# Sums of the queries' fourth powers on TensorE: one form of the operands in all steps instead of two

## The chip, the cores and the metric

The kernel runs on one core of a Trainium2 chip. The metric is the device time of one execution in microseconds; the times given are medians of several runs of the same program. The core has five engines with queues of their own that work side by side and wait for one another at semaphores: TensorE (PE in the profile, its weight loads PEld), VectorE (DVE), ScalarE (ACT), GpSimd (POOL) and SyncE (SP, which issues most DMAs).

## The reference

One layer of a vision tower on four batches of 4096 tokens with 256 channels. First a tokenizer (a Fourier transform over patches of 16 time steps, folded with its weights into one product), then an attention that is linear in the tokens, then a mixture of eight experts of which each token uses two.

The attention is what matters here:

```
q2 = q * q;  q2s = sum(q2, channels)
q2 = l2_normalize(q2 / (q2s + EPS_DIV), axis=channels)
kv = einsum('bnc,bnd->bcd', k2, v)
t2 = einsum('bnc,bcd->bnd', q2, kv) / sqrt(N)
attn = v + t2
```

Normalising `q2` by its own length cancels the division by `q2s`. What is left is one number per token: the root of the sum of the fourth powers of its 256 query channels. The change is about how this sum is formed.

## The kernel before, in words

Tokens are worked in 128 tiles of 128 (`ALL = 128`), 32 to a batch. The first phase is one loop of 181 steps (`STEPS`), which every engine runs through in the order of its own block of code. In step `s` the tokenizer embeds tile `s` (`embed`, 24 matmuls), older tiles go through normalisation, keys and the sums over keys (`turn`, `keys`, `add_kx`), and with `u = s - LEAD`, `LEAD = 40`, tile `u` goes through attention (`product_1`, `product_2`), and still older ones through the second normalisation and the router (`turn_2`, `route`, `ranks`). The tokenizer ends after step 127, so the steps from 128 on have less for TensorE to do. The order on each engine is the order in which the code is written; nothing reorders it. After the loop a second phase runs the experts over 142 blocks of 256 rows.

Queries are worked for groups `G` of four tiles, 32 groups in all:

- ScalarE squares them from PSUM (`squares`, line 871) and squares again into `q4`, a tile of 2 x 512 columns of 32-bit data (`fourth_powers`, line 880). `q4` is one buffer, written again for each group.
- For `G < LATE_NORMS`, VectorE adds the two halves into `q4s` (`sum_q4`, line 1214), ScalarE rounds that to the reduced 32-bit type F32R as `q4_hi` (`q4_high`, line 887), and VectorE forms the rest `q4_lo` (`q4_low`, line 1218).
- TensorE sums over the channels, which lie on the partitions, by a product with two columns of ones (`sum_norms`). The data are the stationary operand, so each matmul loads 128 x 128 of them and streams 2 columns. For `G < LATE_NORMS` it takes 8 matmuls of F32R data (lines 578 and 579: four tiles, high and low part). For the others it takes 8 matmuls of plain 32-bit data straight from `q4` (line 576: four tiles, two halves).
- `root_norms` (ScalarE, line 900) takes the root, `scales_of_queries` (VectorE, line 1265) the reciprocal.

`LATE_NORMS = (ALL - LEAD) // 4 + 1 = 23`: groups 0 to 22 go the first way, groups 23 to 31 the second. `sum_norms(G)` is the last thing that TensorE does in step `LEAD + 4G - 1`, behind `turn`; what stands behind it is the `embed` of the next step. For `G` = 0, 8, 16 and 24, the first groups of a batch, it also waits until VectorE has made that batch's matrix `m_at` (lines 1238 and 1241). VectorE's two instructions and ScalarE's one stand in the step before (`s % 4 == 2`).

The helper `three` (lines 285 to 287) issues most of the other matmuls: each product of split operands as three matmuls, high by high, low by high, high by low. Lines 285 to 287 therefore appear for many tiles, and the tile's name tells which product it is: `w_tok` is the tokenizer.

Of the kernel before, what the change touches and what calls it, by code (L numbers as in the profile page):

```python
# [23 lines left out]
ALL = B * TILES  # L24
# [23 lines left out]
LEAD = TILES + 8  # L48
# [1 line left out]
STEPS = ALL + LEAD + 13  # L50
SETS = [(0, NBLOCKS // 2), (NBLOCKS // 2, NBLOCKS // 2)]
LATE_COUNT = STEPS - 4
LATE_NORMS = (ALL - LEAD) // 4 + 1
YR = 6
SETUP_LOADS = 17
PIECES = 16
# [5 lines left out]
def build(nc, a, out):  # L62
    ctx = ExitStack()
    with ctx:
# [432 lines left out]
        def _(pe):  # L497
# [66 lines left out]
            def sum_norms(G):  # L564
                if G >= LATE_NORMS:
                    pe.wait_ge(q4_made, G + 1)
                else:
                    pe.wait_ge(q4_split, G + 1)
                pe.wait_ge(q2_made, G + 1)
                if G % CHUNKS == 0:  # L570
                    pe.wait_ge(m_ready, G // CHUNKS + 1)
                for t in range(4):
                    o = s4_at[:, 2 * t:2 * t + 2]
                    if G >= LATE_NORMS:
                        for c in range(DC):
                            mm = pe.matmul(o, q4[:, c, t * P:t * P + P], ones32[:, :], start=c == 0, stop=c == DC - 1)
                        continue
                    pe.matmul(o, q4_hi[:, t * P:t * P + P], ones_r[:, :], start=True, stop=False)
                    mm = pe.matmul(o, q4_lo[:, t * P:t * P + P], ones_r[:, :], start=False, stop=True)
                mm.then_inc(s4_made, 1)  # L580
# [211 lines left out]
        def _(act):  # L792
# [80 lines left out]

            def fourth_powers(G):
                act.wait_ge(q2_made, G + 1)
                if G >= 1:
                    act.wait_ge(q4_summed, min(G, LATE_NORMS))
                if G > LATE_NORMS:
                    act.wait_ge(s4_made, G)
                act.activation(q4[:].rearrange("p c t -> p (c t)"), q2[:, G % 2].rearrange("p c t -> p (c t)"), ACT.Square)\  # L880
                   .then_inc(q4_made, 1)

            def q4_high(G):
                act.wait_ge(q4_summed, G + 1)
                if G >= 1:
                    act.wait_ge(s4_made, G)
                act.activation(q4_hi[:], q4s[:], ACT.Copy).then_inc(q4_hi_made, 1)
# [103 lines left out]
            for s in range(STEPS):  # L991
# [43 lines left out]
                if s % 4 == 1 and 0 <= u + 3 < ALL:  # L1035
                    squares((u + 3) // 4)
                    fourth_powers((u + 3) // 4)
                if s % 4 == 2 and 0 <= (u + 2) // 4 < LATE_NORMS:
                    q4_high((u + 2) // 4)
# [8 lines left out]
        def _(dve):  # L1048
# [119 lines left out]
            def xn_low(t):  # L1168
                dve.wait_ge(xn_hi_made, t + 1)
                dve.tensor_tensor(xn_lo[:, t % 4, :], xn32[:, t % 2, :], xn_hi[:, t % 4, :], ALU.subtract)\  # L1170
                   .then_inc(xn_lo_made, 1)
# [40 lines left out]
            def sum_q4(G):  # L1212
                dve.wait_ge(q4_made, G + 1)
                dve.tensor_tensor(q4s[:], q4[:, 0, :], q4[:, 1, :], ALU.add).then_inc(q4_summed, 1)
# [231 lines left out]
            for s in range(STEPS):  # L1446
# [20 lines left out]
                if 0 <= s - 4 < ALL:  # L1467
                    xn_low(s - 4)
                if s % 4 == 2 and 0 <= (u + 2) // 4 < LATE_NORMS:
                    sum_q4((u + 2) // 4)  # L1470
# [188 lines left out]
```

## Time and profile before

| | us |
|---|---|
| median of 3 runs | 1624.76 (1623.08 to 1626.66) |
| the profiled execution, own time | 1628.66 |
| its span in the trace | 1626.8 |
| TensorE busy | 1486.4 (91%) |
| VectorE busy | 1176.0 (72%) |
| ScalarE busy | 1088.9 (67%) |
| GpSimd busy | 770.4 (47%) |

The span holds three stretches: the steps with the tokenizer (up to about 866 us; the changed groups lie in 216 to 866), the steps after it with a hand-over (866 to 1083 us), and the experts (from 1083 us). The page's row of TensorE reads 9 tenths or more in nearly all slices of the first and third stretch, and 8 and less between slices 22 and 27. Matmuls are pipelined: the duration of one in the trace is its latency, and several overlap. How much of TensorE an instruction takes is therefore read from the distance between starts, not from the duration.

### The profile page before, as it was taken

What the parts mean: (1) busy time and instruction counts of PE and PEld (TensorE: products, weight loads), DVE (VectorE), ACT (ScalarE), POOL (GpSimd) and SP (SyncE); (2) the same over time, 40 slices, a digit from 0 to 9 for tenths busy, and PEclk for the clock granted to TensorE, in tenths of its full rate; (3) what the DMA queues carried; (4) which work ended last, traced back from release to release, by engine and by line L of the source; (5) the groups of instructions that cost most, each with busy time, mean ns of one, the idle gap of its engine ahead of it and who ended that gap; (6) DMA issues with size and microseconds to landing.
All of it is one profiled execution on the core that took longest, in us unless ns stands there. A gap on an engine that the chain in (4) does not pass through costs nothing. (4 is left out here: it accounts for less than half of the span.)

```text
span 1626.8 us, 45210 instructions
## 1 busy us (share of the span) xinstructions
PE 1486.4 (91%) x13581; PEld 1315.4 (81%) x13581; DVE 1176.0 (72%) x4004; ACT 1088.9 (67%) x2697; POOL 770.4 (47%) x720
## 2 busy tenths in 40 slices
PE   7899999999999999999998888528999999989985
PEld 6899989898988998889987666417899998777764
DVE  6577657788878788887877777637888886555552
ACT  1588857787777877777778565526788875444442
POOL 0075101143333433433434444544565667888887
PEclk9999999999999999999999898758999999999997
DMA  3555422243333333333322533264455557888886
GB/s 113 189 164 155 147 80 84 74 123 116 111 106 117 110 117 116 119 104 112 118 73 86 193 99 100 79 198 125 142 164 167 158 168 139 142 134 143 141 137 88
DMA packets 149256, 205.32 MB, mean 126 GB/s; under 512 B 20064, under 2 KB 116704, under 8 KB 148512
## 3 DMA queue, kind: packets, MB, share of 16 engines
q1 hardware_dynamic: 109472, 131.10, 27.4%
q0 software_dynamic: 39552, 71.34, 19.2%
q8 instruction: 120, 1.97, 0.5%
q14 instruction: 112, 0.92, 0.2%
HBM read 105.29 MB, written 97.07 MB: 124 GB/s over the span
## 5 line engine op out<-in xcount | busy, mean ns | idle before, releaser
L1570 POOL DMA_INDIRECT out<-y_all,row_at x284 | 374.2, 1318 | 171.3 <-DVE y_all L1424 80.7
L1557 POOL DMA_INDIRECT xs_rows<-xrow,slot_u x256 | 252.6, 987 | 252.7 <-DVE slot_u L1312 176.3
L285 PE MATMUL bank<-w_tok,x_hi 128*128 128x256 f32 x1024 | 304.5, 297 | 5.5 <-DVEq L275 3.2
L286 PE MATMUL bank<-w_tok,x_lo 128*128 128x256 f32 x1024 | 291.3, 285 | 0.0
L287 PE MATMUL bank<-w_tok,x_hi 128*128 128x256 f32 x1024 | 290.9, 284 | 0.0
L1534 POOL TENSOR_TENSOR k4acc<-k4acc,k 128x256 f32<-128x256 f32 x124 | 98.0, 790 | 346.0 <-ACT k L834 341.6
L938 ACT ACTIVATE g_all<-bank,col 128x256 f32<-128x256 f32 x284 | 119.2, 471 | 136.7 <-PE bank L287 136.7
L285 PEld LDWEIGHTS bank<-w_tok,x_hi 128*128 128x128 f32 x1024 | 197.8, 193 | 9.7 <-issue 4.5
L286 PEld LDWEIGHTS bank<-w_tok,x_lo 128*128 128x128 f32 x1024 | 198.1, 193 | 0.6
L287 PEld LDWEIGHTS bank<-w_tok,x_hi 128*128 128x128 f32 x1024 | 197.7, 193 | 0.0
L285 PE MATMUL bank<-xT_all,w 128*128 128x256 f16 x568 | 157.4, 277 | 11.0 <-issue 8.8
L285 PE MATMUL bank<-w,g_hi_all 128*128 x568 | 156.0, 275 | 8.1 <-DVE g_lo_all L1398 8.1
L286 PE MATMUL bank<-xT_all,w 128*128 128x256 f16 x568 | 157.5, 277 | 0.0
L287 PE MATMUL bank<-xT_all,w 128*128 128x256 f16 x568 | 157.0, 276 | 0.0
L287 PE MATMUL bank<-w,g_hi_all 128*128 x568 | 156.1, 275 | 0.0
L286 PE MATMUL bank<-w,g_lo_all 128*128 x568 | 156.0, 275 | 0.0
L699 PE MATMUL bank<-ident,xg_all 128*128 128x128 f16 x1136 | 89.0, 223 | 41.0 <-DMA xg_all<-xs_rows 40.4
L699 PEld LDWEIGHTS bank<-ident,xg_all 128*128 128x128 f16 x1136 | 75.0, 100 | 51.8 <-issue 43.7
L819 ACT ACTIVATE xn<-h_a,norm_by,rstd 128x255 f32<-128x255 f32 x128 | 76.3, 596 | 57.0 <-DVE norm_by L1160 57.0
L849 ACT ACTIVATE h_a<-bank 128x256 f32<-128x256 f32 x128 | 47.8, 373 | 89.2 <-PE bank L287 84.4
L1186 DVE BATCH_NORM_STATS2 st<-h_a 128x6 f32<-128x256 f32 x128 | 54.1, 422 | 73.8 <-ACT h_a L849 73.8
L1398 DVE TENSOR_TENSOR g_lo_all<-g_all,g_hi_all 128x512 f16<-128x512 f32 x142 | 98.6, 694 | 10.9 <-issue 0.4
(220 smaller groups left out, 4648.2 us busy)
## 6 DMA issues: line engine op xcount, KB each, us to landing
xg_all<-xs_rows SPq DMA_DIRECT2D x142, 260.0 KB
x_raw<-x_in SPq DMA_DIRECT2D x128, 288.0 KB, 2.9
h_rows<-h_a SPq DMA_DIRECT2D x128, 128.0 KB, 1.7
h_b<-h_rows SPq DMA_DIRECT2D x128, 128.0 KB, 2.7
xs_rows<-xnT SPq DMA_DIRECT2D x18, 260.0 KB, 2.8
out<-y_all,row_at POOLq DMA_INDIRECT x284
xrow<-w_in SPq DMA_DIRECT2D x16, 256.0 KB, 3.5
w<-xrow SPq DMA_DIRECT2D x32, 128.0 KB, 3.0
```

Of the source, the lines that this page charges most:

```text
L285: eng.matmul(o, hi, w_hi, start=first, stop=False, skip_group_check=free)
L286: eng.matmul(o, lo, w_hi, start=False, stop=False, skip_group_check=free)
L287: return eng.matmul(o, hi, w_lo, start=False, stop=last, skip_group_check=free)
L699: mm = pe.transpose(o[:, x * BLOCK + hh * P:x * BLOCK + hh * P + P], xg[n % UC][:, hh, x * P:x * P + P], ident16[:, :])
L819: act.activation(xn32[:, t % 2, 0:D - 1], h_a[:, t % HA, 0:D - 1], ACT.Identity, scale=rstd[:, t % 4:t % 4 + 1], bias=norm_by[:, t % 4:t % ...
L849: act.activation(h_a[:, g % HA, :], half(0, 0), ACT.Copy).then_inc(h_kept, 1)
L938: ins = act.activation(g32[n % UC][:, f * BLOCK:f * BLOCK + BLOCK], half(1 + n % 2, f), ACT.Gelu, scale=1.0 / WS, bias=col_1[:, ds(e, 1), ...
L1186: dve.bn_stats(st[:, g % 4, :], h_a[:, g % HA, :])
L1398: dve.tensor_tensor(g_lo[s], g32[s], g_hi[s], ALU.subtract).then_inc(g_split, 1)
L1534: pool.tensor_tensor(k4acc[:, p, :], k4acc[:, p, :], k4[:, t % 2, :], ALU.add).then_inc(k4_added, 1)
L1557: pool.indirect_dma_start(xs_rows[x], bass.IndirectOffsetOnAxis(slot_u[:, t // 4 % 2, t % 4, x:x + 1], 0), xrow[:, t % RING, :].bitcast(F3 ...
L1570: pool.indirect_dma_start(out, bass.IndirectOffsetOnAxis(row_at[:, r, hh:hh + 1], 0), y[r][:, hh * D:hh * D + D], None, compute_op=ALU.add ...
```

## The change

`LATE_NORMS` becomes 0, so all 32 groups go the second way: `sum_q4`, `q4_high` and `q4_low` are never called, and `sum_norms` always takes `q4` itself. The second hunk keeps `fourth_powers` from waiting for `q4_summed`, which nothing increments any more; it waits instead for `s4_made` of the group before (the next line of the code), in every group from 1 on.

```diff
-LATE_NORMS = (ALL - LEAD) // 4 + 1
+LATE_NORMS = 0
@@
             def fourth_powers(G):
                 act.wait_ge(q2_made, G + 1)
-                if G >= 1:
+                if 1 <= min(G, LATE_NORMS):
                     act.wait_ge(q4_summed, min(G, LATE_NORMS))
                 if G > LATE_NORMS:
                     act.wait_ge(s4_made, G)
```

On TensorE, at the end of the last step of a group of four, between `turn` (line 528) and the next tile's `embed` (`w_tok`):

```order
 L528 MATMUL bank<-ident,xn 128x128 x2
-L578 MATMUL bank<-ones_r,q_hi 128x2
-L579 MATMUL bank<-ones_r,q_lo 128x2
-L578 MATMUL bank<-ones_r,q_hi 128x2
-L579 MATMUL bank<-ones_r,q_lo 128x2
-L578 MATMUL bank<-ones_r,q_hi 128x2
-L579 MATMUL bank<-ones_r,q_lo 128x2
-L578 MATMUL bank<-ones_r,q_hi 128x2
-L579 MATMUL bank<-ones_r,q_lo 128x2
+L576 MATMUL bank<-ones,q 128x2 x8
 L285 MATMUL bank<-w_tok,x_hi 128x256
 L286 MATMUL bank<-w_tok,x_lo 128x256
```

Eight matmuls stand in the place of eight, at the same point of the order, in each of the 23 groups.

On ScalarE, in the third step of a group of four; `q_hi<-q4s` is the rounding, the row above it keeps the turned rows of the keys' side (`xnT`), the row below starts the next step. In the names `q` stands for every tile of the queries, `h_b` for the rows of attention:

```order
 L894 ACTIVATE q_hi<-q 128x256
 L856 ACTIVATE xnT<-bank 128x2x128
-L887 ACTIVATE q_hi<-q4s 128x512
 L908 ACTIVATE xn_32<-h_b,norm_by,rstd 128x256
 L828 ACTIVATE k_hi<-k,k_scale 128x256
```

The one instruction goes, the rest keeps its order. On VectorE the rows of lines 1214 and 1218 go in the same step, 23 of each, and nothing else moves.

## Rows read from the trace of the kernel before

**Rows 1.** Busy time by stretch: start:end, length, each engine's busy time (instructions), clock, DMA
```profile
216.00:866.00 650.00, 641.48 (x5826) 579.32 (x5824) 522.76 (x1929) 498.71 (x1294) 220.43 (x239) 0.99 0.34 105
866.00:1083.00 217.00, 151.12 (x1365) 121.51 (x1364) 148.99 (x687) 114.01 (x260) 108.09 (x113) 0.81 0.36 121
```

**Rows 2.** Waits of TensorE in 216 to 866 us: us in total, times, longest
```profile
PE bank L578 <- DVE m_at L1241: 5.6, 3, 2.7
PE bank L679 <- ACT minv L1009: 0.4, 2, 0.2
```

**Rows 3.** TensorE in time, tile starts of one group of four steps: start, duration
```profile
583.67 0.47 PE L285 MATMUL bank<-w_tok,x_hi 128*128 128x256 f32 x1
...
589.80 0.36 PE L285 MATMUL bank<-w_tok,x_hi 128*128 128x256 f32 x1
...
596.42 0.36 PE L285 MATMUL bank<-w_tok,x_hi 128*128 128x256 f32 x1
596.63 0.28 PE L286 MATMUL bank<-w_tok,x_lo 128*128 128x256 f32 x1
...
599.38 0.40 PE L614 MATMUL bank<-ident,xrow 128*128 128x128 f16 x4
599.61 0.27 PE L285 MATMUL bank<-w_k,xnT 128*128 128x256 f16 x1
...
602.31 0.38 PE L528 MATMUL bank<-ident,xn 128*128 128x128 f32 x2
602.45 0.25 PE L578 MATMUL bank<-ones_r,q_hi 128*128 128x2 f32 x1
...
603.34 0.36 PE L285 MATMUL bank<-w_tok,x_hi 128*128 128x256 f32 x1
```

**Rows 4.** The two forms by line, whole trace: duration min/median/max ns, first and last start
```profile
L578 PEld LDWEIGHTS bank<-ones_r,q_hi x92: 186/192/192, 224.8 to 866.1; 128*128 128x128 f32 x92
L576 PEld LDWEIGHTS bank<-ones,q x144: 186/192/338, 891.3 to 1026.1; 128*128 128x128 f32 x144
```

**Rows 5.** TensorE in time, around three groups of line 576 and one of line 670
```profile
447.26 0.51 PE L670 MATMUL bank<-ones,k4acc 128*128 128x2 f32 x4
447.62 0.36 PE L285 MATMUL bank<-w_tok,x_hi 128*128 128x256 f32 x1
...
891.44 1.85 PE L576 MATMUL bank<-ones,q 128*128 128x2 f32 x16
893.14 0.27 PE L285 MATMUL bank<-w_k,xnT 128*128 128x256 f16 x1
...
911.69 2.87 PE L576 MATMUL bank<-ones,q 128*128 128x2 f32 x16 [1.20 <-DVE m_at L1241]
914.42 0.37 PE L285 MATMUL bank<-w_vo,xnT 128*128 128x256 f16 x1
...
929.95 1.92 PE L576 MATMUL bank<-ones,q 128*128 128x2 f32 x16
931.73 0.27 PE L285 MATMUL bank<-w_vo,xnT 128*128 128x256 f16 x1
```

**Rows 6.** By line, 216 to 866 us: count, busy us, mean ns, idle before
```profile
L1218 DVE TENSOR_TENSOR q_lo<-q4s,q_hi 128x512 fp32r<-128x512 f32 x23 | 16.0, 694 | 0.9 <-ACT q_hi L887 0.9
L887 ACT ACTIVATE q_hi<-q4s 128x512 fp32r<-128x512 f32 x23 | 14.8, 642 | 0.0
```

**Rows 7.** Busy time and clock after three waits for line 1241; columns as in rows 1
```profile
226.50:229.70 3.20, 3.20 (x17) 3.20 (x17) 0.72 (x2) 1.18 (x4) 0.73 (x1) 0.50 0.43 131
457.50:461.70 4.20, 4.19 (x24) 4.20 (x25) 3.82 (x25) 0.62 (x2) 0.00 (x0) 0.61 0.35 105
694.00:698.00 4.00, 4.00 (x41) 3.95 (x41) 3.55 (x25) 0.75 (x2) 0.00 (x0) 1.00 0.38 111
```

**Rows 8.** In time, where the last changed group ends
```profile
867.74 0.20 PE L651 MATMUL bank<-hot,earlier 128*128 128x64 f16 x1 [1.22 <-DVE hot L1290]
```

**Rows 9.** ScalarE in time, the root behind the group of rows 3
```profile
607.73 0.15 ACT L900 ACTIVATE q_n<-bank 128x4 f32<-128x4 f32 x1
```

## The prediction

> **What bounds the kernel now.** I read the stages first, then TensorE's waits, then TensorE in time, then the two forms of the sum by line, and last the places where the step loop meets a wait.
>
> The busy time by stretch [rows 1] says where the change acts and on what ground. From 216 to 866 us, where all 23 changed groups lie, TensorE is busy 641.5 of 650 us, VectorE 522.8 and ScalarE 498.7. In the stretch behind it TensorE is busy 151 of 217 us; there the groups already take the second form. The third stretch has none of this work. So the question is whether TensorE really paces the first stretch, since the change puts work on it and takes work off two engines with 20% to spare.
>
> TensorE's waits there [rows 2] are 5.6 us in three places (the matrix `m_at` at the start of a batch) and 0.4 us in two. That is 6.0 us of 650. But a duration in the trace is a latency of about 0.25 us, so a wait shorter than that would hide. I therefore checked one plain step against the distances between starts [rows 3]. The tokenizer's matmuls stand (599.38 - 596.63) / 23 = 0.120 us apart, so its 24 take 2.87 us; `turn_2` takes 599.61 - 599.38 = 0.23; keys, products and sums over keys take 602.31 - 599.61 = 2.70; the two transposes of `turn`, with loads of the same size as the sum's matmuls, 2 x 0.11 = 0.22 (the 0.11 is worked out below). Sum 6.02 us. The plain step lasts 589.80 - 583.67 = 6.13 us. So at most 0.11 us per step, 0.45 per group of four steps, can be a hidden wait. TensorE is the bound of this stretch, and a microsecond put on it should come out at the end: what follows (the steps without tokenizer, the hand-over, the experts) starts from where this stretch ends.
>
> **The change part by part.**
>
> *The eight matmuls of the old form.* The group starts at 602.45 and the next tokenizer matmul at 603.34 [rows 3]: 0.89 us for eight, 0.111 each. The two columns that they stream cannot be what takes this; it is the load of 128 x 128 elements in front of each.
>
> *The eight of the new form.* In the trace by line [rows 4] line 576 has 144 loads for the 9 groups that already use it, 16 a group, while line 578 has 92 for 23, 4 a group and with line 579 8. So a matmul of plain 32-bit data is carried out as two, each with its own load, and the loads last the same 192 ns. 16 slots of 0.111 us make 1.78 us. The groups of line 576 in the next stretch agree [rows 5]: 931.73 - 929.95 = 1.78 us (five of the nine measure just this), and 893.14 - 891.44 = 1.70. These follow and precede other work than the changed groups will, so I take the slot from rows 3 and the count from rows 4: +0.89 us a group.
>
> From below, the nearest row is the sum of the keys, line 670 [rows 5], the same form inside the crowded stretch: four pieces in 447.62 - 447.26 = 0.36 us, 0.09 each. It would give 16 x 0.09 = 1.44, +0.55 a group. From above, the group at 911.69 took 2.73 us, part of it at a lower clock: +1.84. I take 0.89, since 1.78 is the measured length of most groups of line 576.
>
> The Trainium skill speaks against so small a step: "FP8 and Floating Point Precision", section TensorE Precision Notes, has true 32-bit products go through the array in four passes. By it a group would have 32 slots, 3.55 us, +2.66 us each. The trace shows two records for each such matmul and 1.78 us a group, so I go by the trace and keep the rule as a rival.
>
> *Number of groups that pay.* 23 change. The last, in step 127, is followed by a wait of 1.22 us for VectorE's `hot` that ends at 867.74 [rows 8]: this wait covers the 0.89 us. VectorE comes there with 0.69 us less to do (line 1218 [rows 6], in the step before), so `hot` may even come earlier, but TensorE is then the late one at about 867.74 - 1.22 + 0.89 = 867.4: between 0 and -0.3 us, I take -0.2. The other 22 pay in full: 22 x 0.89 = 19.6 us. Bounds for the 22: 12.1 and 40.
>
> *What goes on VectorE and ScalarE.* VectorE loses line 1218, 16.0 us, and line 1214 with the same columns and about the same time: some 32 us; ScalarE loses line 887, 14.8 us [rows 6]. They lie beside a TensorE that is the bound, so their worth is what TensorE waits for. Of its 6.0 us [rows 2], the 0.4 us of line 679 wait for ScalarE's root of the key norms; line 887 stands a few instructions ahead of it in ScalarE's queue, so both waits of 0.2 us go: -0.4. The 5.6 us for `m_at` do not: VectorE is itself idle in this chain, since the matrix is a product of that same step and the chain starts at line 679; TensorE also arrives as much earlier as the chain starts. Below nothing, the hidden 0.45 us a group could go too: -10 us as the bound; I take 0, because a plain step, in which neither line stands, keeps the same 0.11 us as others.
>
> *The moved wait.* `fourth_powers(G)` now waits for `s4_made` of group G-1 rather than for VectorE's sum. ScalarE has by then already passed the same event in its own queue (`root_norms` of that group stands one step ahead), so nothing is queued behind this wait: 0. The root itself needs the sum 0.89 us later than now: it runs at 607.73 [rows 9], 4.4 us after the sum's end at 603.34, so it still does not wait. If it did, ScalarE's kept tiles would be late behind it; bound 0.
>
> *The clock.* The granted clock fell to half of its 2.4 GHz behind two of the three `m_at` waits [rows 7]: from 226.50 to 229.70 it is 0.50, from 457.50 to 461.70 on average 0.61; behind the third (694 to 698) it stays 1.00. Before these TensorE had stood 2.7, 1.5 and 1.5 us and then done 0.89 us of two-column matmuls. Price of one such spell: half of 3.2 us, 1.6, or 0.39 x 4.2 = 1.6; in tokenizer slots somewhat less, so 1.5. With 1.78 us of such matmuls behind the wait the third probably falls too: 0.6 x 1.5 = +0.9.
>
> *Sum.* 19.6 - 0.2 - 0.4 + 0.9 = +19.9 us. The profiled execution took 1628.66 us, its span 1626.8; it would become 1648.6. The median of the runs shown is 3.9 us below that execution, and the difference is what I carry over: 1624.76 + 19.9 = 1644.7 us. From the bounds: with +0.55 a group, 1624.8 + 12.1 + 0.3 = 1637; above, the spells of low clock in the stretch from 866 to 1083 us (mean clock 0.81, rows 1) may fall otherwise, a few of 1.5 us either way: up to about 1652.
>
> **The rivals.**
>
> *A spell of low clock in every group.* 1.78 us of two-column matmuls in the middle of each group of steps could be little enough activity for the clock to fall as it does behind the waits. Price 1.5 us in each of the 19 groups that now have none (22 less the three of rows 7): 28.5 on top, 1673 us. For it: the group at 911.69 [rows 5], behind a wait, ran partly at low clock. Against: the groups at 891.44 and 929.95 with the same 1.78 us and no wait ahead kept their pace, and 20 groups of 0.89 us show no fall. The Trainium skill, "TensorE: Matmul & The Clock Gate", Part 1, has the low clock as the default state that activity releases; that is the direction of this rival.
>
> *Four passes.* 22 x 2.66 = 58.5 instead of 19.6: 1683 us. Only against it: the 144 loads for 72 matmuls [rows 4].
>
> *Cheap halves.* The 0.09 us slots of the key sums hold for all: 1637 us.
>
> *Not slower.* The place is the slot itself. In the crowded stretch a TensorE with work queued behind the sum could load the second halves beside the previous products, so that 16 pieces take no longer than eight now (0.056 us each), and the relief of VectorE and ScalarE gives back the hidden 0.45 us a group: -10 us, 1615 us. It decides from where a piece costs under (0.89 + 0.45) / 16 = 0.084 us. For it: in the key sums a piece takes 0.09, near that point. Against: lines 578 and 579 stand in the very same place with loads of the same length and take 0.111, and the plain step shows no sign that VectorE paces it. With partial relief alone (0.45 us a group back, slots of 0.111) it is 1635, still slower.
>
> **How the numbers follow.** Forecast 0.84 (1644.7 us), cheap halves or partial relief 0.06, low clock in every group 0.05, four passes 0.01, not slower 0.04 (nearly all of it faster). The range of the forecast reaches down to the cheap halves, 1637, and up to 1652 for the clock's spells; that leaves out some 1 to 2 in 10. A measurement of this kernel can tell about 0.2%, 3.2 us, from no change. Faster by more than that 0.03, within it 0.01, slower 0.96.
>
> **What the next profile would show.** Line 576 with 512 records and lines 578, 579, 887, 1214 and 1218 gone; starts of a group of line 576 and the tokenizer matmul behind it 1.78 us apart in the first stretch; the step that now lasts 603.34 - 596.42 = 6.92 us [rows 3] lasting 7.8, the plain step still 6.13; VectorE's busy time 32 us and ScalarE's 15 us lower; TensorE's waits still only those for `m_at`; the third stretch as long as now, some 543 us, begun some 20 us later. I would be wrong if the group took 1.4 us or less, if the plain steps became shorter (then VectorE or ScalarE had paced them), or if the clock's row fell below 0.99 in the first stretch.

## The result

The changed kernel takes 1635.24 us in the median of 5 runs (1632.5 to 1635.45), the kernel before 1624.76 (1620.88 to 1626.66): ratio 1.0063, 95% interval 1.0046 to 1.0080. It is slower by 10.5 us. The forecast was 19.9 us slower, and the time lies below the stated range (1637 to 1652).

The busy time by stretch of the kernel after (columns as in [rows 1]; the stretches end at about the same places of the program):

```profile
216.00:880.00 664.00, 657.83 (x5996) 602.66 (x5996) 503.52 (x1883) 491.93 (x1273) 219.56 (x239) 0.99 0.33 103
880.00:1093.00 213.00, 146.29 (x1385) 118.58 (x1382) 149.53 (x689) 114.40 (x262) 108.62 (x113) 0.85 0.37 125
1093.00:1633.00 540.00, 488.37 (x4828) 424.76 (x4828) 359.58 (x1015) 334.12 (x783) 373.67 (x284) 0.97 0.68 145
```

The stretch with the tokenizer is 14 us longer than the 650 us of [rows 1], the two others a few us shorter. Those few us are no effect to explain. Over the twelve kernels of this study that have the same work there (all but e8 and e11 below), the time from the last tokenizer matmul to the first block of the experts came out at 214.6 to 220.8 us, and the rest at 536.4 to 543.8, in no order that follows the edits; the profiled execution of before was at the long end of both (220.8 and 543.8). What the change does is in the first stretch. There the last tokenizer matmul starts 15.2 us later than before (877.5 for 862.3), of which 1.2 us arose ahead of the first changed group.

The waits of TensorE's matmuls in that stretch, after:

```profile
PE bank L576 <- DVE m_at L1241: 5.6, 3, 2.7
PE bank L670 <- ACT kxT L1014: 0.3, 1, 0.3
PE bank L663 <- DVE kxs L1209: 0.2, 1, 0.2
```

These are as forecast: the 5.6 us for `m_at` stay, line 679's 0.4 us [rows 2] have gone. One group of steps after, TensorE in time, to be laid beside [rows 3]:

```profile
612.04 1.84 PE L576 MATMUL bank<-ones,q 128*128 128x2 f32 x16
613.75 0.36 PE L285 MATMUL bank<-w_tok,x_hi 128*128 128x256 f32 x1
...
617.62 0.27 PE L287 MATMUL bank<-w_k,xnT 128*128 128x256 f16 x1
617.73 0.27 PE L285 MATMUL bank<-w_vo,xnT 128*128 128x256 f16 x1
...
618.99 0.28 PE L287 MATMUL bank<-m_at,q_hi 128*128 128x256 f32 x1
619.11 0.28 PE L285 MATMUL bank<-xn_hi,k_hi 128*128 128x256 f16 x1
...
622.39 0.47 PE L285 MATMUL bank<-w_tok,x_hi 128*128 128x256 f32 x1
```

The step that ends with the sum lasts 7.81 us (from 605.94, where the tokenizer's matmuls of that step begin) where it lasted 6.92: +0.89, to the hundredth what was forecast. So it is in 18 of the 22 groups. Group 2 pays 0.71, as a wait of 0.18 us for line 1255 stood in this step before, and in the three groups where TensorE waits for `m_at` the step moved by other things too (+0.45 to +1.06). But the step behind it, the one with the queries and the router's ranks, lasts 622.39 - 613.75 = 8.64 us. In the kernel before it lasted 9.12. The same step of before:

```profile
607.22 0.27 PE L287 MATMUL bank<-w_k,xnT 128*128 128x256 f16 x1
607.58 0.28 PE L285 MATMUL bank<-w_vo,xnT 128*128 128x256 f16 x1
...
608.84 0.28 PE L287 MATMUL bank<-m_at,q_hi 128*128 128x256 f32 x1
609.18 0.27 PE L285 MATMUL bank<-xn_hi,k_hi 128*128 128x256 f16 x1
...
612.46 0.47 PE L285 MATMUL bank<-w_tok,x_hi 128*128 128x256 f32 x1
```

Between 607.22 and 607.58 lie 0.36 us where 0.11 is the pace, and between 608.84 and 609.18 0.34 where 0.12 is: two waits, 0.25 + 0.22 = 0.47 us, both shorter than a matmul's latency, so that the durations of neighbours overlap them and TensorE's matmul row counts no idle time. After, both distances are 0.11 and 0.12. The matmuls behind them are the first of `product_1`, which waits until VectorE has read the tile before (line 1255), and the first of `add_kx`, which waits for VectorE's low part of the keys (line 1175). The step lasts 9.1 us before and 8.64 after in 16 of the 22 groups. The other six had no such wait: groups 0 to 2 have no ranks yet, groups 8 and 16 come behind the wait for `m_at`, and group 21 lasts 8.64 us in both kernels. So 22 x 0.89 - 16 x 0.47 - 0.18 = 19.6 - 7.5 - 0.2 = 11.9 us, and the median moved by 10.5; the interval of the ratio is 7.5 to 13.0 us. In the two profiled executions the three groups at `m_at` add 1.8 us to that, mostly by longer spells of lower clock behind the second and third wait, and a wait at line 663 most of another 0.3; with the 1.2 ahead of the first group these make up the 15.2.

Group 21 shows the cause within the kernel before. The tokenizer's input ends there, so one of the two pieces of line 1180 that otherwise stand in VectorE's queue ahead of line 1255 is missing; VectorE goes from line 1269 straight to the ranks:

```profile
837.35 0.40 DVE L1269 TENSOR_TENSOR xrow<-xn,xrow 128x256 f16<-128x256 f32 x1
837.67 0.38 DVE L1278 MAX8 top<-bank 128x8 f32<-128x8 f32 x4
```

It reaches line 1255 0.67 us earlier in the step, and TensorE does not wait.

The profile of before did show these waits, in a row that had not been read: the weight loads' own waits (PEld), which are not hidden behind a latency. The waits of the weight loads in 216 to 866 us, before:

```profile
PEld bank L285 <- DVE h_b L1255: 6.0, 17, 0.4
PEld bank L285 <- issue: 4.1, 17, 0.3
```

Sixteen of the first kind stand in the steps with ranks (the seventeenth is the 0.18 us in group 2), and sixteen of the second, whose releaser the profile could not name (its seventeenth stands at a tokenizer matmul, at 274.27 us). After, the 32 in the steps with ranks have gone, and so has that of group 2; the one of line 285 that is left is the tokenizer's:

```profile
PEld bank L576 <- issue: 6.2, 3, 2.9
...
PEld bank L285 <- issue: 0.2, 1, 0.2
```

### The profile page after: what moved, and what is told of

Its sections match the earlier page's. It is cut to its first block and busy times, and to the rows that moved or that the text cites. A ratio compares the mean times of both kernels' runs of the same rounds, so it can differ in the third digit from the quotient of the medians.

```text
span 1633.6 us, 45487 instructions
## 1 busy us (share of the span) xinstructions
PE 1495.1 (92%) x13765; PEld 1335.6 (82%) x13765; DVE 1155.2 (71%) x3958; ACT 1081.5 (66%) x2674; POOL 769.1 (47%) x720
```

## The experiments

Two explanations fit the two traces. **Cover**: VectorE is late at line 1255 by its own queue, whatever TensorE does; 0.89 us more of TensorE's work ahead of that point merely fill time in which TensorE would have waited. **Relief**: VectorE comes earlier because lines 1214 and 1218 have gone. VectorE in time, before:

```profile
596.80 0.76 DVE L1180 TENSOR_TENSOR x_lo<-x_raw,x_hi 128x576 fp32r<-128x576 f32 x1
597.47 0.45 DVE L1223 TENSOR_TENSOR q_lo<-q,q_hi 128x256 fp32r<-128x256 f32 x1
597.90 0.69 DVE L1218 TENSOR_TENSOR q_lo<-q4s,q_hi 128x512 fp32r<-128x512 f32 x1
598.50 0.42 DVE L1191 TENSOR_TENSOR xnT<-bank,xnT 128x256 f16<-128x256 f32 x1
...
607.10 0.42 DVE L1255 SCALAR_TENSOR_TENSOR h_b<-bank,att 128x256 f32<-128x256 f32 x1
```

and after:

```profile
606.31 0.76 DVE L1180 TENSOR_TENSOR x_lo<-x_raw,x_hi 128x576 fp32r<-128x576 f32 x1
...
616.02 0.42 DVE L1255 SCALAR_TENSOR_TENSOR h_b<-bank,att 128x256 f32<-128x256 f32 x1
```

From line 1180 to line 1255 VectorE's queue ran without a pause, 10.30 us before and 9.71 after: 0.59 less, which is line 1218's place in the queue (598.50 - 597.90 = 0.60). So VectorE came 0.59 us earlier and TensorE 0.89 us later, 1.48 us together, where 0.47 was needed for both waits. Either alone would do. The waits of TensorE are then 0.47 us less the work put on TensorE ahead of them and less what VectorE comes earlier, and never below nothing. The runs test this sum from both sides.

**TensorE's part without the relief** (e1_keep_work):

```diff
+SPLIT_SUMS = 0
-                if G >= LATE_NORMS:
+                if G >= SPLIT_SUMS:
                     pe.wait_ge(q4_made, G + 1)
-                    if G >= LATE_NORMS:
+                    if G >= SPLIT_SUMS:
                         for c in range(DC):
```

(ScalarE's waits in `fourth_powers` and `q4_high` follow; the three instructions of the split stay.)

> TensorE sums the fourth powers in the new form in all groups, as in the changed kernel, but VectorE and ScalarE still do all the work of the old form (lines 1214, 1218, 887), whose results nobody reads. Theory A (cover): in the first step of a group of four TensorE waited 0.47 us for VectorE before the change, and any 0.89 us of TensorE work ahead of it covers that; then this kernel takes as long as the changed one, 1635 us, and the step with queries and ranks lasts 8.64 us. Theory B (relief): the 0.47 us went because VectorE lost lines 1214 and 1218; with them back TensorE waits again, the step lasts 9.1 us, and the kernel takes 1635 + 17 x 0.47 = 1643 us.

1635.47 us, ratio 1.0073 (1.0052 to 1.0093), the same as the changed kernel; steps of 7.81 and 8.64 us. VectorE again needs 614.87 - 604.57 = 10.30 us from line 1180 to line 1255, as before, and TensorE still does not wait. Cover holds and relief as the cause of the missing half falls: what VectorE and ScalarE were spared was worth nothing in the changed kernel.

**The relief without TensorE's part** (e2_relief_only), and **line 1218 alone** (e3_no_low):

```diff
+SPLITS_MADE = 1
-                if s % 4 == 2 and 0 <= (u + 2) // 4 < LATE_NORMS:
+                if s % 4 == 2 and 0 <= (u + 2) // 4 < SPLITS_MADE:
                     q4_low((u + 2) // 4)
```

(e3; in e2 `sum_q4` and `q4_high` likewise.)

> The kernel before, with lines 1214, 1218 and 887 run for group 0 alone; TensorE sums with the eight matmuls of the old form in groups 0 to 22, but from group 1 on it reads group 0's split (so norms of groups 1 to 22 are left out). Both theories: VectorE comes 0.6 us or more earlier, so the waits of 0.25 and 0.22 us in the step with ranks go: 17 x 0.47 = 8 us less than before, 1617 us, that step 8.64 us. If the waits have nothing to do with VectorE's load: 1625 us.

> The kernel before, with line 1218 alone left out from group 1 on (the low part of groups 1 to 22 is that of group 0). VectorE's queue shows no idle time between line 1180 in the last step of a group and line 1255 in the next, and line 1218 stands in it with 0.6 us. If this one instruction makes VectorE late: waits of 0.47 us gone, 1617 us. If line 1214 or ScalarE's line 887 is what matters: 1625 us.

e2: 1616.07 us, ratio 0.9953 (0.9936 to 0.9969). e3: 1613.63 us, ratio 0.9932 (0.9912 to 0.9952). Both have steps of 6.91 and 8.64 us. One instruction of 0.69 us that runs on an engine with 20% to spare was holding TensorE up 16 times; without it alone the whole wait is gone. By the steps that is 16 x 0.47 = 7.5 us; the medians give 8.2 (e2) and 10.6 (e3).

**Line 1214 alone** (e4_no_add), the same edit at `sum_q4`.

> The kernel before, with line 1214 alone left out from group 1 on (the halves are added for group 0 only, so norms of groups 1 to 22 are left out). Line 1214 is as long as line 1218, but behind it VectorE waits 0.17 us for ScalarE (line 918) anyway. If what counts is VectorE's unbroken queue from line 1180 on, its time is lost in a longer wait there: 1624 to 1625 us, the step with ranks still 9.1 us. If VectorE's whole load counts: 1614 to 1617 us, as without line 1218.

1622.14 us, ratio 0.9993 (0.9979 to 1.0007); the step with ranks still 9.12 us, and the waits of the weight loads as before (the kernel has one line more, so 1255 is 1256 here):

```profile
PEld bank L286 <- DVE h_b L1256: 6.1, 17, 0.4
PEld bank L286 <- issue: 4.1, 17, 0.3
```

The same duration, in the same step, on the same engine, and no gain that stands clear of the noise: behind line 1214 VectorE pauses for ScalarE, so its time does not reach line 1255. In e4 the pauses are longer by what line 1214 took, 0.35 + 0.33 us where the kernel before has one of 0.17:

```profile
594.82 0.43 DVE L1187 BATCH_NORM_STATS2 st<-h_a 128x6 f32<-128x256 f32 x1 [0.35 <-ACT h_a L850]
595.86 0.43 DVE L1270 TENSOR_TENSOR xrow<-xn,xrow 128x256 f16<-128x256 f32 x1 [0.33 <-ACT xrow L919]
```

**Half of the cover** (e6_extra4):

```diff
+                if G < LATE_NORMS:
+                    for t in range(4):
+                        mm = pe.matmul(s4_at[:, 6:8], q4_hi[:, 3 * P:3 * P + P], ones_r[:, :], start=t == 0, stop=t == 3)
                 mm.then_inc(s4_made, 1)
```

> The kernel before with four more matmuls of the old form (line 578's, repeated into the last tile's sum, so that its norm is left wrong) behind the eight of each of groups 0 to 22: 0.445 us of TensorE work more a group, VectorE's and ScalarE's work unchanged. Theory A (cover): in the 17 groups followed by a step with ranks they lie in the wait of 0.47 us and cost nothing; the other 5 cost 0.445 each: +2.2 us, 1627 us. Theory B (relief only): 22 x 0.445 = +9.8 us, 1634.6 us.

1624.58 us, ratio 1.0013 (0.9997 to 1.0028). The step with the sum grew from 6.92 to 7.36, the one behind it shrank from 9.12 to 8.68. The sum says 0.47 - 0.445 = 0.03 us of wait left; 8.68 - 8.64 = 0.04. TensorE's work is free in such a group up to 0.47 us and costs in full from there on. That is the curve on which the change lies: 0.89 put on, 0.42 paid.

**Cheaper sums** (e10_rounded_sum, e11_rounded_all, e8_direct). In the first VectorE writes the sum of the halves as F32R, four matmuls read it, and lines 887 and 1218 go; in e11 so in all groups; in e8 ScalarE writes `q4` as F32R and eight matmuls read it.

```diff
-                    pe.matmul(o, q4_hi[:, t * P:t * P + P], ones_r[:, :], start=True, stop=False)
-                    mm = pe.matmul(o, q4_lo[:, t * P:t * P + P], ones_r[:, :], start=False, stop=True)
+                    mm = pe.matmul(o, q4s[:, t * P:t * P + P], ones_r[:, :], start=True, stop=True)
```

> Groups 0 to 22 sum from the halves' sum rounded to F32R by VectorE itself: lines 887 and 1218 go, and TensorE has four matmuls instead of eight; the low part of the sum is left out. The waits of 0.47 us in 17 groups go and four slots of 0.111 in 22 groups: 1624.3 - 8 - 9.8 = 1606.5 us. If the waits are covered in any case and only one of the two can be had: 1614 us.

> e10_rounded_sum with that form in all 32 groups: the last 9 lose 12 slots (1.3 us) of TensorE each but VectorE gets line 1214 back (0.68 us) where TensorE often waits for it. If TensorE's slots counted there: 9 x 1.3 = 12 us less, 1596 us; if VectorE's work does: 9 x 0.68 = 6 us more, 1614 us. I expect between, near 1604 us, since TensorE waits for ScalarE's root behind these sums and VectorE's queue is the late one elsewhere.

> The changed kernel with q4 written by ScalarE as F32R (rounded) and read by eight matmuls of that type in all 32 groups: no work for it on VectorE, no line 887, and no second pass for the matmuls; the low parts are left out. Against the changed kernel 8 slots of 0.111 less in 22 groups, 19.6 us: 1635.3 - 19.6 = 1615.7 us, or a few us less still, since the 9 later groups lose 8 slots each too, though TensorE has idle time there. A slot of another length for this type would show as a step of another length than 6.91 us.

e10: 1608.09 us, ratio 0.9910 (0.9891 to 0.9930); steps of 6.46 and 8.98 us. The sum says: 0.47 + 0.445 less cover - 0.59 earlier = 0.33 us of wait; the step shows 0.34. The expectation had counted both gains in full. By the steps the gain is 22 x 0.445 + 16 x 0.14 = 12.0 us, so 1612; that the time came out within 1.6 us of the expected 1606.5 is luck. e11: 1607.58 us, ratio 0.9896 (0.9880 to 0.9912), no different from e10, where 1604 was expected: twelve slots less in each of the last nine groups, with line 1214 back on VectorE, were no gain. e8: 1610.83 us, ratio 0.9930 (0.9910 to 0.9950); steps of 6.91 and 8.64, so eight F32R matmuls take eight slots where eight of plain 32-bit data take sixteen. Its time is 4.9 us below the expected 1615.7. In e3, e8, e10, e11 and e13 (below) the medians fall 3 to 6 us further than the steps of the first stretch account for; where that comes from was not found. All three leave out the low parts and give the norms with fewer bits.

**Moving the instruction instead of dropping it** (e9_pool_low, e12_defer_x, e13_both, e14_defer_x_later). e9 runs line 1218 on GpSimd:

```diff
+            def q4_low(G):
+                pool.wait_ge(q4_hi_made, G + 1)
+                if G >= 1:
+                    pool.wait_ge(s4_made, G)
+                pool.tensor_tensor(q4_lo[:], q4s[:], q4_hi[:].bitcast(F32), ALU.subtract).then_inc(q4_split, 1)
```

> The kernel before, with line 1218 moved from VectorE to GpSimd, right behind its addition of the keys' fourth powers in the same step; nothing is left out. GpSimd needs 0.79 us for 256 columns, so some 1.5 us for 512, and is idle two thirds of this stretch. If VectorE's lateness is the whole matter: as without line 1218, 1614 to 1617 us. If the two engines slow each other or the sum now comes too late for TensorE: 1620 us or more, with a wait at line 578's place.

1621.0 us, ratio 0.9986 (0.9973 to 1.0000): most of the gain did not come, and most of the steps with ranks lasted 9.0 us, not 8.64. Of the two causes thought of, a late sum is out: no new wait appeared at line 578. VectorE itself lost the time again. Two of its instructions in that stretch, and GpSimd's at the first, in this kernel (its line 1267 is line 1269 of the kernel before, its 1530 is 1534):

```profile
485.73 0.74 POOL L1530 TENSOR_TENSOR k4acc<-k4acc,k 128x256 f32<-128x256 f32 x1
485.83 0.94 DVE L1267 TENSOR_TENSOR xrow<-xn,xrow 128x256 f16<-128x256 f32 x1
...
488.45 0.42 DVE L1282 CAST xrow<-ids_f 128x4 uint32<-128x4 f32 x1
```

Line 1267, 0.43 us in e3, took 0.94, and two instructions of 0.16 us (the one shown among them) took 0.42 and 0.36. Laid beside e3, the instruction behind the first starts 0.29 us later, the one behind the other two 0.19 more, so that line 1180 to line 1255 was 10.18 us instead of 9.71. The first has a ready reading: in the kernel before, an instruction of VectorE with two inputs met GpSimd's addition too (line 1175 at 600.37, 0.93 us instead of 0.47). The Trainium skill, "SBUF — State Buffer", section SBUF: two separate sides, has the two engines take a shared pair of ports in turn, for a whole instruction, when VectorE reads two inputs from SBUF; this overlap agrees in direction, with 0.51 us more where the two overlapped for 0.64. Why the two short ones lasted longer was not tested.

e12 keeps all work and moves one piece of line 1180, which stands in VectorE's queue ahead of line 1255 and is needed five steps later:

```diff
-                for c, q in quarters_at(s):
+                for c, q in quarters_at(s) if s % 4 != 3 else []:
                     x_low(c, q)
@@ (behind xn_low)
+                for c, q in quarters_at(s - 1) if s % 4 == 0 and s > 0 else []:
+                    x_low(c, q)
```

> The kernel before with one piece of VectorE's order changed and all work kept: the low part of the tokenizer's input (line 1180, 0.67 us) that stands in the last step of each group of four moves into the next step, behind the instructions that TensorE waits for there (lines 1255 and 1175). It is needed only five steps later. The cover model says that TensorE's wait in the step with ranks is 0.47 us less what VectorE comes earlier, so it goes: 17 x 0.47 = 8 us, 1616 us, the step 8.64 us instead of 9.12, the step before still 6.91. If the late x_lo now holds up the next load or embedding, or the queue is late for another reason: 1624 us or more.

> The same move on top of the kernel with four matmuls of the rounded sum (e10_rounded_sum, low part of the sum left out). There the step with ranks lasted 8.98 us, a wait of 0.34 left, because TensorE's own cover had become 0.445 us shorter. With VectorE 0.67 us earlier it should last 8.64: 17 x 0.34 = 5.8 us, 1608 - 6 = 1602 us. If the 0.34 is no wait for VectorE: 1608 us.

e12: 1625.63 us, ratio 1.0007 (0.9995 to 1.0020), the step 9.03 us: neither the 1616 us nor the 8.64 expected. The waits for lines 1255 and 1175 had gone from the steps with ranks, and another had come. TensorE's waits and its weight loads' in 211 to 860 us:

```profile
PE bank L285 <- DVE pos L1297: 3.6, 16, 0.2
...
PEld bank L285 <- issue: 7.1, 17, 0.4
PEld bank L578 <- issue: 6.2, 3, 2.9
```

The queries' matmuls now came 0.39 us later for line 1297, which the moved piece had pushed back. e13, the same move on e10: 1605.74 us, ratio 0.9891 (0.9873 to 0.9910), where 1602 was expected; the step lasts 8.88 us for 8.98, little, and for the same reason. e14 puts the piece behind line 1297 as well, next to the other piece of that step:

> As e12_defer_x, but the moved piece of line 1180 stands behind line 1297 too, next to the other piece of that step. In e12_defer_x the waits for lines 1255 and 1175 were gone and a new one of 0.39 us stood before the queries' matmuls, for VectorE's line 1297, which the moved piece had pushed back. The cover model then says: now no wait in the step with ranks, 8.64 us instead of 9.12, 17 x 0.47 = 8 us less, 1616 us, with all arithmetic kept. If VectorE's queue meets TensorE in yet another place: the step stays near 9.0 us and the time near 1624 us.

1617.76 us, ratio 0.9952 (0.9939 to 0.9966), the step 8.64 us in every group with ranks, the step before it 6.92. Of the 34 short waits of the weight loads the 32 in the steps with ranks are gone; the two left, in 211 to 860 us, are those of group 2 and of the tokenizer's matmul:

```profile
PEld bank L285 <- DVE h_b L1255: 0.2, 1, 0.2
PEld bank L285 <- issue: 0.2, 1, 0.2
```

This version is 7.8 us faster than the runs of the kernel before made beside it (1625.59), and 17.5 us below the changed kernel, with the same instructions on every engine and the same arithmetic as the kernel before; only one of VectorE's stands elsewhere. With a rounded sum e13 goes to 1605.7.

The two steps and the time of the kernels (each was run with the kernel before beside it, whose medians are the range in the first line; step lengths are distances between starts of tokenizer matmuls; "put on" is what is added to TensorE's work ahead of the wait, "earlier" what VectorE comes earlier at line 1255):

| kernel | put on | earlier | step with sum | step with ranks | median us |
|---|---|---|---|---|---|
| before | 0 | 0 | 6.92 | 9.12 | 1623.8 to 1625.6 |
| after | 0.89 | 0.59 | 7.81 | 8.64 | 1635.2 |
| e1 | 0.89 | 0 | 7.81 | 8.64 | 1635.5 |
| e6 | 0.445 | 0 | 7.36 | 8.68 | 1624.6 |
| e4 | 0 | 0 | 6.91 | 9.12 | 1622.1 |
| e3 | 0 | 0.6 | 6.91 | 8.64 | 1613.6 |
| e8 | 0 | 0.6 | 6.91 | 8.64 | 1610.8 |
| e9 | 0 | 0.12 | 6.91 | 9.0 | 1621.0 |
| e10 | -0.445 | 0.6 | 6.46 | 8.98 | 1608.1 |
| e12 (new wait, line 1297) | 0 | 0.67 | 6.91 | 9.03 | 1625.6 |
| e14 | 0 | 0.67 | 6.92 | 8.64 | 1617.8 |

## Why the prediction was wrong, step by step

- *TensorE is the bound of the stretch.* Right in the steps with the sum and in the plain ones, wrong in one step of four. The step of the prediction that failed is the check of hidden waits: it was made on a plain step, found 0.11 us, and the text spread that over the group ("at most 0.11 us per step, 0.45 per group"). The step with ranks, where VectorE comes from its longest unbroken queue, was never laid out; it held 0.47 us. It is sheer chance that 0.45 and 0.47 are so near, for the 0.11 is hardly a wait at all: the first two tokenizer matmuls of a step stand 596.63 - 596.42 = 0.21 us apart [rows 3] and not 0.12, in every step, and the sum of the parts left that 0.09 out.
- *The eight matmuls.* The step grew by 0.89 us, as forecast; the group itself takes 613.75 - 612.04 = 1.71 us from its first start, not 1.78, but that start comes 0.07 us later behind `turn` (0.21 us for 0.14). Six of the nine groups of line 576 in the trace of before measure 1.78, not five. The count of two pieces a matmul, the slot of 0.111 us and the choice against four passes held.
- *22 groups pay in full, 19.6 us.* This term was mis-sized: 16 groups pay 0.42, one 0.71 and five 0.89, 11.9 us (what the clock did in the three groups at `m_at` is left aside). It was called the cost of TensorE's slots, and it was that less what they covered. The expectations of the runs still counted 17 groups with the wait; one of their seventeen lay elsewhere.
- *VectorE and ScalarE's relief is worth 0.4 us.* Right in the changed kernel (e1 equals it), but by a wrong reason. The text held that VectorE paces nothing. It paced TensorE 16 times, by 0.47 us, and the added work covered that. The reason given, that a plain step shows no wait, could not tell: line 1218 delays VectorE in the step with ranks, which is not a plain one. On the kernel before, the same relief is worth 8.2 us (e2).
- *The last group is covered by the wait for `hot`.* Right that it does not pay: after, the ranks' matmul follows the sum at once, with no wait. Counted from the transposes of `turn` it comes 0.47 us earlier than before, where 0.2 was taken.
- *The moved wait and the root cost nothing.* Right; neither shows in a wait of the trace after.
- *The clock.* The third wait for `m_at` was followed by a spell of lower clock in the profiled execution after (the matmuls slow from 706.49 to 709.70; the granted clock is 0.91 from 704 to 724 us, where it was 1.00 before from 694 to 712), as thought; but such spells came and went between kernels with the same edit at that place (e14 has none, e2 a long one), so this term is within what one execution differs from the next.
- *The rivals.* "Partial relief" inside the last rival gave 1635 us, the measured time, with 0.45 us a group coming back; it got a small share of 0.06, and its cause was wrong, since e1 shows the time without any relief; that its number fits is luck. A low clock in every group and four passes did not occur.

## What to carry to other kernels

An engine that looks fully busy can still wait in pieces shorter than its latency; look at distances between starts in *every* kind of step, and at the waits of the weight loads, before work on it is priced in full. What is put on an engine ahead of a wait is free up to the length of the wait, and what is taken from the engine waited for is worth no more than that; the two do not add. And an instruction on an engine with time to spare is not free if it stands in an unbroken queue ahead of something that the bound engine waits for: here moving one such instruction gave more than any change to the sum that keeps its bits.

## What the runs showed of the hardware

Eight matmuls of plain 32-bit data with two streamed columns took 16 slots, 1.71 to 1.78 us, and eight of F32R data 8 slots, 0.89 us. That two-pass price held behind both kinds of neighbours. A subtraction of 128 x 512 in 32 bits, 0.69 us on VectorE, took 1.31 us on GpSimd, and moving it there shifted GpSimd's other work onto VectorE's: e9 gained 2.8 us on the kernel before beside it, where freeing VectorE alone gained 8.2 (e2) and 10.6 (e3).
